# A gathered group at the third place of the order, and the third picked group's first picks dealt over four pairs

### What is the reference?

```python
e = jnp.stack([tbl_0[ids[:, 0]], ..., tbl_39[ids[:, 39]]], axis=1)   # 2048 x 40 x 32
idx_i, idx_j = _pair_indices(40)                                     # 780 pairs
xi, xj = e[:, idx_i, :], e[:, idx_j, :]
t = jnp.einsum('bpe,pef->bpf', xi, W)
p = jnp.einsum('bpf,bpf->bp', t, xj)
h = p @ dense_w + dense_b                                            # 2048 x 16
z = (h - mu) * jax.lax.rsqrt(var + LN_EPS) * gamma + beta
h = jnp.concatenate([z, dense_ctx], axis=1)
h = jnp.maximum(h @ W_top1 + b_top1, 0.0)
h = jnp.maximum(h @ W_top2 + b_top2, 0.0)
y = h @ W_top3
```

### What does the change do?

The order of the groups becomes picked, picked, gathered, picked, gathered x 6. The third picked group stands at place 3, first used at pair 4 and no longer at pair 2, and a gathered group at place 2. In the first chunk the eight picks of the third picked group are dealt over pairs 0 to 3, two at each, where four stood at each of pairs 0 and 1; their one-hots are made two pairs ahead, the first four before the loop, where they stood between the halves of the same pair. The new group 2 is transposed before the loop in the first chunk, and for later chunks at pair 47 of the chunk before. The picks for the next chunk lie one pair later (6, 30, 40 for 5, 29, 39), and the ten operations of the layer norm lie on pairs 3 to 10 for 3 to 13, with ScalarE's root at pair 6 for 9.

```diff
+KINDS = "PPGPGGGGGG"
+PICK_S = [s for s in range(GROUPS) if KINDS[s] == "P"]
+GATHER_S = [s for s in range(GROUPS) if KINDS[s] == "G"]
...
+OWN_LEAD = 2
...
-COLS_AT = {FIRST[s] - 3: s for s in range(PG, GROUPS)}
-PICK_AT = {p: (g, v) for g, at in enumerate((5, 29, 39)) for v, p in enumerate([*range(at, at + 4), *range(at + 5, at + 9)])}
...
-OWN_PICKS = {0: [(2, 0), (2, 1), (2, 2), (2, 3)], 1: [(2, 4), (2, 5), (2, 6), (2, 7)]}
-OWN_HOTS = {(0, 0): [(2, 0), (2, 1)], (0, 1): [(2, 2), (2, 3)], (1, 0): [(2, 4), (2, 5)], (1, 1): [(2, 6), (2, 7)]}
+COLS_AT = {FIRST[s] - 3 if FIRST[s] >= 3 else NP - 3: s for s in GATHER_S}
...
+PICK_AT = {p: [(g, v)] for g, at in enumerate((6, 30, 40)) for v, p in enumerate([*range(at, at + 4), *range(at + 5, at + 9)])}
+
+OWN_PICKS = {p: [(2, 2 * p), (2, 2 * p + 1)] for p in range(4)}
...
-LN_AT = {3 + n + (1 if n > ROOT_OP else 0): n for n in range(LN_OPS)}
-ROOT_AT = 3 + ROOT_OP + 1
+LN_AT = {3: (0, 1), 4: (2, 3), 5: (4, 5), 7: (6,), 8: (7,), 9: (8,), 10: (9,)}
+ROOT_AT = 6
...
+            for p in range(OWN_LEAD):
+                for g, v in OWN_PICKS.get(p, []):
+                    hots(0, g, v)
+            for s in GATHER_S:
+                if FIRST[s] < 3:
+                    cols(0, s)
             for c in range(CHUNKS):
                 for p in range(NP):
                     for half in (0, 1):
                         multiply(c, p, half)
-                        if c == 0:
-                            for g, v in OWN_HOTS.get((p, half), []):
-                                hots(0, g, v)
+                    if c == 0:
+                        for g, v in OWN_PICKS.get(p + OWN_LEAD, []):
+                            hots(0, g, v)
                     if p in COLS_AT:
-                        cols(c, COLS_AT[p])
...
+                        s = COLS_AT[p]
+                        if FIRST[s] > p:
+                            cols(c, s)
+                        elif c + 1 < CHUNKS:
+                            cols(c + 1, s)
```

More of the change, by code:

```diff
@@ L22 @@
 ROW = SLOTS * EMB
+KINDS = "PPGPGGGGGG"
+PICK_S = [s for s in range(GROUPS) if KINDS[s] == "P"]
+GATHER_S = [s for s in range(GROUPS) if KINDS[s] == "G"]
 PICK_P = 128
 PICKED = ((2, 3, 12, 17), (19, 24, 32, 33), (34, 35, 36, 37))
-PG = len(PICKED)
+PG, GG = len(PICK_S), len(GATHER_S)
 GATHERED = (38, 39, 4, 5, 7, 8, 9, 10, 13, 15, 16, 18, 25, 26, 31, 0, 11, 20, 21, 23, 29, 1, 6, 14, 22, 27, 28, 30)
-FIELD_AT = [f for g in PICKED for f in g] + list(GATHERED)
-PICK_V = 8
-PART = SLOTS * PICK_V * EMB
+FIELD_AT = [f for s in range(GROUPS) for f in
+            (PICKED[PICK_S.index(s)] if s in PICK_S else GATHERED[SLOTS * GATHER_S.index(s):SLOTS * GATHER_S.index(s) + SLOTS])]
+PICK_V = [8, 8, 8]
+STAGE_AT = [sum(PICK_V[:g]) * SLOTS * EMB for g in range(PG + 1)]
 PARTS = 3
@@ L56, with picks_at @@
 HOT_LEAD = 2
+OWN_LEAD = 2
 HOT_RING = 4
 STAGE_SLOT = 3
-assert PG * PART <= (X_RING - STAGE_SLOT) * BT * ROW
+assert STAGE_AT[-1] <= (X_RING - STAGE_SLOT) * BT * ROW
 TURNS = CB // 32
-COLS_AT = {FIRST[s] - 3: s for s in range(PG, GROUPS)}
-PICK_AT = {p: (g, v) for g, at in enumerate((5, 29, 39)) for v, p in enumerate([*range(at, at + 4), *range(at + 5, at + 9)])}
-PIECES = list(PICK_AT.values())
-OWN_PICKS = {0: [(2, 0), (2, 1), (2, 2), (2, 3)], 1: [(2, 4), (2, 5), (2, 6), (2, 7)]}
-OWN_HOTS = {(0, 0): [(2, 0), (2, 1)], (0, 1): [(2, 2), (2, 3)], (1, 0): [(2, 4), (2, 5)], (1, 1): [(2, 6), (2, 7)]}
+COLS_AT = {FIRST[s] - 3 if FIRST[s] >= 3 else NP - 3: s for s in GATHER_S}
+PIECES = [(g, v) for g in range(PG) for v in range(PICK_V[g])]
+PICK_AT = {p: [(g, v)] for g, at in enumerate((6, 30, 40)) for v, p in enumerate([*range(at, at + 4), *range(at + 5, at + 9)])}
+OWN_PICKS = {p: [(2, 2 * p), (2, 2 * p + 1)] for p in range(4)}
 DW_EARLY = 4 * 8
+def picks_at(c, p):
+    return PICK_AT.get(p, []) if c + 1 < CHUNKS else []
 MLP_KINDS = [("rows", 0), ("turn", 0)] + [("layer1", m) for m in range(M1)] + [("layer2", m) for m in range(M2)] \
@@ L115, in side_uses @@
                 out += [("mlp", c - 1, n) for n, places in enumerate(MLP_PLACES) if places[0] == p]
-            if c + 1 < CHUNKS and p in PICK_AT and PICK_AT[p][1] == 0:
-                out.append(("pick", c + 1, PICK_AT[p][0]))
+            out += [("pick", c + 1, g) for g, v in picks_at(c, p) if v == 0]
     return out
@@ L132, in sem @@
             return ctx.enter_context(nc.semaphore(name))
-        index = sb("index", [128, GROUPS - PG, CHUNKS, TURNS], I32)
-        base = sb("base", [128, GROUPS - PG])
+        index = sb("index", [128, GG, CHUNKS, TURNS], I32)
+        base = sb("base", [128, GG])
         x_rows = sb("x_rows", [128, X_RING, TURNS, EMB])
@@ L138, in tower @@
         w_sb = sb("w_sb", [128, W_COLS])
-        parts = [sb(f"parts{g}", [PICK_P, PARTS, PART], BF16) for g in range(PG)]
+        parts = [sb(f"parts{g}", [PICK_P, PARTS, STAGE_AT[g + 1] - STAGE_AT[g]], BF16) for g in range(PG)]
         wide = sb("wide", [PICK_P, 2, SLOTS, CB], FP16)
         hot = sb("hot", [PICK_P, HOT_RING, SLOTS, CB], BF16)
-        iota_sb = sb("iota_sb", [PICK_P, 2, PICK_V])
+        iota_sb = sb("iota_sb", [PICK_P, 2, PICK_V[0]])
         dw = sb("dw", [128, NH * 2, DENSE])
@@ L175, in tower @@
         stage = x_rows[0:PICK_P, STAGE_SLOT:, :, :].rearrange("p a b n -> p (a b n)")
-        tables_sb = [stage[:, g * PART:(g + 1) * PART] for g in range(PG)]
+        tables_sb = [stage[:, STAGE_AT[g]:STAGE_AT[g + 1]] for g in range(PG)]
         t_ps = ctx.enter_context(nc.psum_tensor("t_ps", [128, T_RING, 2, CB], F32))
@@ L186, in tower @@
         index_in = [sem(f"index_in{i}") for i in range(2)]
-        gathered = [[sem(f"gathered{i}_{s}") for s in range(PG, GROUPS)] for i in range(2)]
+        gathered = [[sem(f"gathered{i}_{s}") for s in GATHER_S] for i in range(2)]
         ids_cast, iota_in = sem("ids_cast"), sem("iota_in")
@@ L215, in group_no, with half_of @@
         def group_no(c, s):
-            return c * PG + s + 1 if s < PG else c * (GROUPS - PG) + s - PG + 1
+            return c * PG + PICK_S.index(s) + 1 if s in PICK_S else c * GG + GATHER_S.index(s) + 1
         def group_ok(s):
-            return pick_ok if s < PG else cols_ok
+            return pick_ok if s in PICK_S else cols_ok
         def mlp_no(c, n):
             return c * MLP_STEPS + n + 1
-        def half_of(half):
-            return slice(half * PART // 2, (half + 1) * PART // 2)
+        def half_of(g, half):
+            cut = (STAGE_AT[g + 1] - STAGE_AT[g]) // 2
+            return slice(half * cut, (half + 1) * cut)
         def x_of(c, s):
@@ L237, in _ @@
             for c in range(CHUNKS):
-                for s in range(PG, GROUPS):
-                    if (c, s) == (0, PG):
+                for j, s in enumerate(GATHER_S):
+                    if (c, j) == (0, 0):
                         pool.wait_ge(index_ok, 1)
-                    if (c, s) == (0, PG + 1):
-                        pool.wait_ge(index_ok, GROUPS - PG)
-                    if (c, s) == (0, PG + STAGE_SLOT):
+                    if (c, j) == (0, 1):
+                        pool.wait_ge(index_ok, GG)
+                    if (c, j) == (0, STAGE_SLOT):
                         pool.wait_ge(part_low, 2 * PG)
@@ L251, in _ @@
                             x_rows[:, ring_of(c, s), n, :], None, table,
-                            bass.IndirectOffsetOnAxis(ap=index[:, s - PG, c, n:n + 1], axis=0),
-                        ).then_inc(gathered[c % 2][s - PG], 16)
+                            bass.IndirectOffsetOnAxis(ap=index[:, j, c, n:n + 1], axis=0),
+                        ).then_inc(gathered[c % 2][j], 16)
         @block.sync
@@ L261, in load_wide @@
                     cc, gg = divmod(n - 2, PG)
-                    sp.wait_ge(hot_dve, hots_made(cc, gg, PICK_V - 1, True))
+                    sp.wait_ge(hot_dve, hots_made(cc, gg, PICK_V[gg] - 1, True))
                     if cc > 0:
-                        sp.wait_ge(hot_act, hots_made(cc, gg, PICK_V - 1, False))
+                        sp.wait_ge(hot_act, hots_made(cc, gg, PICK_V[gg] - 1, False))
                 sp.dma_start(wide[:, n % 2, :, :].rearrange("p r n -> p (r n)"),
@@ L271, in load_table @@
             def load_table(g):
-                sp.dma_start(tables_sb[g], pick_tables[:, g * PART:(g + 1) * PART]).then_inc(table_in[g], 16)
+                sp.dma_start(tables_sb[g], pick_tables[:, STAGE_AT[g]:STAGE_AT[g + 1]]).then_inc(table_in[g], 16)
             def load_w(i):
@@ L306, in _, with cols_out @@
         def _(act):
-            def cols_out(c, s):
-                act.wait_ge(hot_used, block_no(c, s, PICK_V - 1) + 1)
+            def cols_out(c, g):
+                s = PICK_S[g]
+                act.wait_ge(hot_used, block_no(c, g, PICK_V[g] - 1) + 1)
                 if c * GROUPS + s >= X_COLS:
@@ L316, in split_high @@
                 act.wait_ge(table_in[g], 16)
```

(73 more changed lines are left out.)

### Where does the old version spend its time?

How to read it: one execution, slowest core, us unless ns; L and a number is a source line. 1 busy time by engine, 2 the same in 40 slices (tenths; PEclk the granted TensorE clock), 3 DMA queues, 4 the chain that set the end, 5 groups by cost and what they waited for, 6 DMA issues and landing times.

```text
span 639.4 us, 10842 instructions
## 1 busy us (share of the span) xinstructions
PE 603.3 (94%) x4544; PEld 178.6 (28%) x4544; DVE 534.7 (84%) x550; ACT 180.4 (28%) x142; POOL 432.0 (68%) x453
## 2 busy tenths in 40 slices
PE   2689977999999999999999999999999999999977
PEld 1223221232332222222323222223323232222232
DVE  6879967899998988889998988889998988799910
ACT  3216330045405420094504410094600010000012
POOL 6777777777777777777777777777777777750000
PEclk9999988999998999999998999999999999999968
DMA  7780100011110100002110110000110010000000
GB/s 220 204 265 14 47 13 14 13 41 21 46 16 14 48 14 14 14 14 48 47 16 14 27 34 14 12 15 15 14 16 14 12 15 15 15 10 1 2 2 1
DMA packets 21963, 22.29 MB, mean 35 GB/s; under 512 B 11110, under 2 KB 19174, under 8 KB 21658
## 3 DMA queue, kind: packets, MB, share of 16 engines
q0 software_dynamic: 14368, 7.42, 7.9%
q1 hardware_dynamic: 5426, 14.04, 7.1%
q10 hardware_dynamic: 2120, 0.14, 0.2%
HBM read 21.60 MB, written 0.06 MB: 34 GB/s over the span
## 4 chain that ended last, share of the span: by engine, by line
PE 80%; POOL 12%; issue 4%; ACT 2%; DMA 1%; DVE 0%; ACTq 0%; SPq 0%; DVEq 0%
PE t_ps L564 30%; PE h_ps L579 26%; POOL x_rows L250 12%; PE side_ps L549 7%; PE t_ps L569 5%; PE side_ps L602 4%; PE side_ps L599 2%; PE t_ps L602 1%; PE t_ps L599 1%; PE side_ps L606 1%; ACT hot L331 1%; PE side_ps L591 1%; PE side_ps L592 1%; ACT hot L334 1%; DMA x_rows<-in_table,index 0%
## 5 line engine op out<-in xcount | busy, mean ns | idle before, releaser
L250 POOL DMA_INDIRECT x_rows<-in_table,index x448 | 431.1, 962 | 137.7 <-issue 135.9
L425 DVE TENSOR_TENSOR u<-t_ps,x_cols 128x1024 f32<-128x1024 f32 x400 | 465.7, 1214 | 61.9 <-PE t_ps L564 55.6
L564 PE MATMUL t_ps<-x_cols,w_sb 32*128 32x512 f32 x1440 | 235.1, 648 | 4.8 <-DVE u L425 3.9
L579 PE MATMUL h_ps<-u,dw 128*16 128x512 f32 x1600 | 217.8, 603 | 0.0
L564 PEld LDWEIGHTS t_ps<-x_cols,w_sb 32*128 32x128 f32 x1440 | 75.7, 186 | 168.4 <-issue 92.8
L549 PE MATMUL side_ps<-hot,parts 128*32 128x512 bf16 x1152 | 80.3, 395 | 19.9 <-DVE hot L483 18.1
L331 ACT ACTIVATE hot<-wide,iota_sb 128x2048 bf16<-128x2048 f16 x36 | 71.8, 1993 | 60.4 <-PE side_ps L549 57.0
L334 ACT ACTIVATE hot<-hot 128x2048 bf16<-128x2048 bf16 x36 | 68.8, 1910 | 1.1
L579 PEld LDWEIGHTS h_ps<-u,dw 128*16 128x16 f32 x1600 | 35.9, 95 | 111.5 <-issue 74.4
L549 PEld LDWEIGHTS side_ps<-hot,parts 128*32 128x32 bf16 x1152 | 23.9, 98 | 95.7 <-issue 57.4
L483 DVE TENSOR_SCALAR hot<-wide,iota_sb 128x2048 bf16<-128x2048 f16 x60 | 45.3, 769 | 0.0
(11 more groups left out here) (54 smaller groups left out, 100.6 us busy)
## 6 DMA issues: line engine op xcount, KB each, us to landing
x_rows<-in_table,index POOLq DMA_INDIRECT x448, 2.4
wide<-wide_scratch SPq DMA_DIRECT2D x12, 512.0 KB
x_rows<-in_pick_tables SPq DMA_DIRECT2D x3, 512.0 KB, 5.7
dw<-in_dense_w SPq DMA_DIRECT2D x4, 336.0 KB, 10.2
w_sb<-in_w_pairs SPq DMA_DIRECT2D x1, 1216.0 KB, 19.1
w_sb<-in_w_pairs SPq DMA_DIRECT2D x1, 960.0 KB, 15.6
w_sb<-in_w_pairs SPq DMA_DIRECT2D x1, 704.0 KB, 9.4
w_sb<-in_w SPq DMA_DIRECT2D x1, 512.0 KB
```

Source lines behind the costliest of these rows:

```text
L250: pool.indirect_dma_start(x_rows[:, ring_of(c, s), n, :], None, table, bass.IndirectOffsetOnAxis(ap=index[:, s - PG, c, n:n + 1], axis=0), ...
L425: nc.vector.tensor_tensor(u[:, n % U_RING], t_ps[:, n % T_RING], x_cols[:, g:g + 1, :].to_broadcast([128, 2, CB]), ALU.mult).then_inc(u_ok, 1)
L564: last = nc.tensor.matmul(t_ps[:, n % T_RING, i, :], w_sb[rows, at:at + ROW], x_cols[rows, x_of(c, a), :], start=True, stop=True)
L579: last = nc.tensor.matmul(h_ps[32 * r:32 * r + DENSE, :], dw[:, 4 * p + r, :], u[:, n % U_RING, i, :], start=p == 0, stop=p == NP - 1)
```

### How fast was the old version?

| | us |
|---|---|
| time, median of 3 runs | 643.35 (642.09 to 643.42) |
| the profiled execution, its own time | 641.24 |
| its span in the profile | 639.4 |
| TensorE matmuls, busy | 603.3 (94%) |
| VectorE, busy | 534.7 (84%) |
| GpSimd, 448 indirect transfers of 962 ns in the mean | 431.1, idle 137.7 between them |
| ScalarE, busy | 180.4 (28%) |
| TensorE's mean granted clock | 0.971 |

### What did the forecast say?

In the first chunk TensorE's one-hot waits and GpSimd's gathers were taken to set the pace in turn; behind it, the same work. 643.35 - 4.4 + 4.4 - 0.5 gave about 642.9 us, range 641.2 to 644.3.

### What happened to the run time?

The kernel needs nearly the same time, 0.46% more.

| | before | after |
|---|---|---|
| time, median us | 642.09 (641.25 to 643.42, 7 runs) | 645.16 (644.66 to 646.23, 7 runs) |
| ratio | | 1.0046, 95% interval 1.0034 to 1.0057 |
| the profiled execution's span, us | 639.4 | 643.6 |
| TensorE busy, us | 603.3 | 606.8 |
| VectorE busy, us | 534.7 | 535.6 |

The kernel became slower by some 3 us. The page of after gives the span and the chain by engine: VectorE, 0% of the chain before, now has 2%. the layer norm's operations.

The account below looks back on a forecast made before the run.

Parts of the forecast that it names:

- the work is the same in number and size: Behind 107 us, after the first chunk's last wait for gathered rows: work unchanged, TensorE waiting only 3.9 and 1.0 us.
- the forecast 4.4 us: First chunk, around the third picked group: most of TensorE's 4.4 us of waits for one-hots was to go.
- The two terms of 4.4 us: First chunk: 4.4 us off TensorE's one-hot waits, 4.4 us onto VectorE's waits for groups 6 and 7; 0 at the end.
- The term of 0.5 us for ScalarE's earlier root: Behind 107 us: the earlier root may take away half of TensorE's 1.0 us of waits for ScalarE's one-hots.
- The way to faster that was named: First chunk: TensorE's clock, said to fall after each one-hot wait, falls less; chance of faster 0.2.
- The way to slower that was named: First chunk: bunched one-hots make 80 gathers 0.03 us longer each, end 2.4 us later, 645.7 us; chance of slower 0.14.

### Why was the prediction wrong?

It said 642.9 us, from the 643.35 us of the three runs known then, with 0.66 for no change and 644.3 as the upper end, and the kernel went from 642.09 to 645.16 us (seven runs of each).

**The main cause.** The change packs the layer norm's first six operations two by two behind pairs 3, 4 and 5 of chunks 1 to 3. There VectorE is the slower of the two engines, and what holds it up there, 0.46 to 1.05 us per chunk, goes to the end. Packing those six alone in the kernel before took 644.62 us for 642.68; the same six, packed the same way at pairs 6 to 8, took 642.54. With only the layer norm put back the changed kernel took 642.55 us for 642.35 before. All else in the change comes to nothing that shows: with the layer norm and the next chunk's picks both back it took 642.37 us.

**The step that failed.** The prediction said that behind the last wait for gathered rows in the first chunk (the gate of group 7, at 107 us) "the work is the same in number and size". It put the packed layer norm at nothing, and took from the small waits of TensorE there (3.9 and 1.0 us) that a move of VectorE's work costs nothing. The number was the same, the place was not. Behind pairs 3 to 5 TensorE has little side work, and at the start of chunk 2 VectorE went from the multiplies of pair 3 past those of pair 5 without one wait for TensorE, in the changed kernel and in the changed kernel with the layer norm put back. Three single operations put its next multiplies off by 0.33 us in all, three pairs of operations by 1.07 us, and the 0.74 us between them was still there where VectorE had gone past pair 5 (9.79 for 9.05 us). By the start times, the second of a pair begins only when the first has ended, where a multiply that needs nothing of it begins before.

**Why the view misled.** The waits of TensorE, 107 to 610 us, show one wait of 4.1 us after the change, and less in all than before (3.9 and 1.0 us), though the end came later. TensorE's hold-up stands in its busy time: at the start of chunk 2 the eight matmuls of one pair's products ran from 345.74 us to the next row at 347.98, 2.24 us without a wait. With the layer norm put back they took 2.01 us, and an undisturbed pair took 1.14 us. The Trainium skill, Perfetto Trace Analysis, section Tensor Engine Instruction (MATMUL, LD_WEIGHTS), says that the end of a matmul in the profile is estimated and not observed; the trace agrees with that as far as it shows 2.24 us of busy TensorE without a wait, in a stretch in which VectorE ran without one. The total is too coarse to show it: 606.8 us after and 603.3 before with the same matmuls, but 605.1 with the layer norm alone put back, which cost nothing that shows. The chain by line is no surer. Over the start of chunk 2 VectorE's multiply has 23.6% of it after the change and no part with the layer norm back, but it has none either in the kernel before with the layer norm packed, which took 645.34 us for 642.35. What shows that VectorE sets the pace there is its own timeline, which has no idle row in that stretch, with the layer norm put back too.

**What held.** The start: the waits for one-hots at the third picked group went, as forecast, and the end gained nothing, since VectorE waits for gathered rows later in the chunk (3.48 and 4.18 us before, 3.72 and 4.39 us after). But less was gained than the forecast 4.4 us, and those two waits grew by 0.24 and 0.21 us and not by the same 4.4: the transpose of the gathered group that now stands third, ahead of the loop, waited 4.82 us for its rows, and TensorE reached pair 2 at 42.64 us for 44.11. The two terms of 4.4 us were thus both too large, and that they cancelled held. The term of 0.5 us for ScalarE's earlier root had the wrong reason: TensorE's 1.0 us of waits for one-hots is gone in the variant that moves the picks and not the root, and still there in the one that moves the root and not the picks. It brought no time that shows (642.55 us with the picks moved, 642.37 with them back, the layer norm back in both).

**The way to faster that was named** was a clock that falls less behind TensorE's waits. Before, it fell behind the wait of 2.06 us (0.50 from 32 to 34 us) and not behind those of 1.26 and 1.08 us (1.00 from 38 to 46 us), so it did not fall after each, as the prediction had it. After, it stood at 0.50 from 36 to 42 us, behind the new wait of 3.95 us: nothing was gained.

**The way to slower that was named** was the pace of the gathers. The gate of group 7 lay 1.82 us later in the one profile of after, and 1.09 us of that was a later first gather. In the profiles of the three variants that kept the new order of groups it lay at 107.37 to 107.78 us, for 107.10 before, and two of those kernels took the time of the kernel before. With the old order it lay at 107.80 and 107.94 us in two other profiles, and the kernel of the second was as fast as before. So it was not what made the loss.

**What stays open.** The chunks account for 1.8 to 2.8 of some 3 us measured; the clock, which fell at different chunk starts in different executions, blurs the rest. The first six operations packed alone cost 1.94 us by the medians and all ten 2.99 us (ratios 1.0040 and 1.0043, whose intervals overlap); whether the last four or the root have a part wasn't tried apart, and one pair of executions shows 0.36 us more where the last four stand. That the 0.35 us of a pair come from the dependence, and not from the two operations' own work, was read from start times and not tried apart.

### What carries over to other kernels?

Before small operations are moved on an engine that is "off the critical path", look at the stretch they go to: VectorE, 84% busy over the span, had no idle row there, and what was added to it reached the end. A view of TensorE's waits with nothing in it is no proof that TensorE sets the pace, and neither is a chain that runs over TensorE alone; the other engine's timeline over that stretch has to be read. Here chained small operations held VectorE less when each stood between larger ones that need nothing of it (0.33 for 1.07 us), and the kernel paid nothing that shows for them at pairs 6 to 8, where TensorE has picks to make in two of the three chunks.

### What did the runs show of the hardware?

At the start of a chunk TensorE does eight tiny steps of two matmuls, 128x16 and 1x16, for the layer norm's rows, some 2.6 us. In some executions, and at some of the three chunk starts, the granted clock fell just behind them: a mean of 0.66 over the 5 us from 485 us after the change, and 1.00 from 190 to 195 us in the same execution, with the same matmuls. A whole stretch of 4 us at 112 us in that execution, behind the wait for the rows of group 7, stood at 0.50, which is the lower of the two levels, 1.2 GHz. A fall at a chunk start cost 1.3 us: chunks 1 and 2 took 145.85 us in the mean with it and 144.56 without, with the layer norm spread or its first six operations packed at pairs 6 to 8. Which starts are hit changes from one execution to the next, so one profile against another can show a shift between chunks that is no effect of the change.
